# Two attentions and two expert layers on one core: norms, divisions, weights and roots in another order, second attention's sums in bf16 parts

**Trace summary.** One profiled execution on the slowest core, in us unless ns is written; L12 is line 12 of the kernel. 1 busy time (PEld: TensorE's weight loads), 2 busy tenths in 40 slices (PEclk: granted clock), 3 DMA queues, 4 the chain that ended last, 5 costly groups with the idle time before them and its releaser, 6 DMA issues.

```text
span 383.6 us, 9620 instructions
## 1 busy us (share of the span) xinstructions
PE 326.1 (85%) x3696; PEld 275.2 (72%) x3725; DVE 232.0 (60%) x703; ACT 174.2 (45%) x454; POOL 221.6 (58%) x156
## 2 busy tenths in 40 slices
PE   7996788888699999988839999999998799788723
PEld 4875577776479999988715877888895788677711
DVE  2667737576475666666607817678787345767505
ACT  1153345454334444544412368777633466455410
POOL 0494555757449999999960007511445166966630
PEclk9998899999999999999986999999999999999955
DMA  8999900003105999996037400000001589887221
GB/s 283 424 398 404 378 3 3 29 2 92 48 28 170 357 376 357 376 362 230 19 110 270 172 0 2 0 2 2 29 29 36 164 265 320 295 284 231 61 68 55
DMA packets 27045, 64.57 MB, mean 168 GB/s; under 512 B 3392, under 2 KB 8960, under 8 KB 24320
## 3 DMA queue, kind: packets, MB, share of 16 engines
q1 hardware_dynamic: 25472, 59.89, 43.9%
q0 software_dynamic: 1536, 4.20, 3.5%
HBM read 54.70 MB, written 9.37 MB: 167 GB/s over the span
## 4 chain that ended last, share of the span: by engine, by line
PE 47%; POOL 17%; DVE 15%; ACT 7%; issue 7%; DMA 4%; another core or an unknown queue 3%; SPq 1%; POOLq 0%; DVEq 0%
POOL area_q L1287 9%; POOL area_w L1300 6%; PE ps L1538 4%; PE ps L1755 3%; PE ps L1550 3%; PE ps L1524 3%; PE ps L1049 3%; PE ps L1051 2%; PE ps L1050 2%; DMA wslot<-blob_dram 2%; PE ps L1401 2%; PE ps L624 2%; PE ps L577 2%; DVE xn L286 1%
## 5 line engine op out<-in xcount | busy, mean ns | idle before, releaser
L1049 PE MATMUL ps<-xeT,wslot 128*128 128x0 bf16 (+1 forms) x384 | 69.3, 221 | 7.9 <-DVE hid L1161 5.1
L1050 PE MATMUL ps<-xeT,wslot 128*128 128x0 bf16 (+1 forms) x384 | 69.0, 221 | 0.0
L1300 POOL TENSOR_TENSOR area_w<-wslot 128x2048 bf16<-128x2048 f32 (+2 forms) x18 | 51.0, 2842 | 11.7 <-DMA wslot<-blob_dram 11.7
L1287 POOL TENSOR_TENSOR area_q<-wslot 128x2048 bf16<-128x2048 f32 x16 | 57.4, 3602 | 0.5 <-DMA wslot<-blob_dram 0.5
L1287 POOL TENSOR_TENSOR area_w<-wslot 128x1024 bf16<-128x1024 f32 x16 | 30.0, 1893 | 41.3 <-DVE area_q L1443 32.2
L1161 DVE TENSOR_TENSOR hid<-ps,hid 128x160 bf16<-128x160 f32 x112 | 35.1, 320 | 25.1 <-ACT hid L1118 24.1
L1051 PE MATMUL ps<-xeT,area_q 128*128 128x0 bf16 (+1 forms) x256 | 45.6, 221 | 0.0
L1049 PEld LDWEIGHTS ps<-xeT,wslot 128*128 128x128 bf16 x384 | 37.5, 98 | 10.5 <-DVE hid L1161 5.9
L1049 PE MATMUL ps<-hid,wslot 128*128 128x0 bf16 (+1 forms) x224 | 39.9, 221 | 0.8 <-POOL area_w L1300 0.7
L1051 PE MATMUL ps<-hid,area_w 128*128 128x0 bf16 (+1 forms) x224 | 39.9, 221 | 0.0
L1050 PE MATMUL ps<-hid,wslot 128*128 128x0 bf16 (+1 forms) x224 | 39.9, 220 | 0.0
(11 more groups left out here) (242 smaller groups left out, 952.5 us busy)
## 6 DMA issues: line engine op xcount, KB each, us to landing
wslot<-blob_dram SPq DMA_DIRECT2D x32, 1024.0 KB, 7.5
wslot<-blob_dram SPq DMA_DIRECT2D x16, 512.0 KB, 5.7
slots_dram<-hid SPq DMA_DIRECT2D x8, 544.0 KB, 11.6
xe<-slots_dram SPq DMA_DIRECT2D x14, 128.0 KB, 4.4
slots_dram<-ye SPq DMA_DIRECT2D x14, 128.0 KB, 4.5
area_x<-x_dram SPq DMA_DIRECT2D x4, 384.0 KB, 5.9
area_w<-wq_dram SPq DMA_DIRECT2D x1, 1024.0 KB, 8.8
area_w<-wk_dram SPq DMA_DIRECT2D x1, 1024.0 KB, 10.8
```

What stands on the lines that cost most here:

```text
L1049: nc.tensor.matmul(out, w_high[:, s, high_at:high_at + P], x_high, start=first, stop=False)
L1050: nc.tensor.matmul(out, w_high[:, s, high_at:high_at + P], x_low, start=False, stop=False)
L1287: nc.gpsimd.tensor_tensor(half_of(w_low1[L][:, s, :], L, half), half_of(wslot[:, s, :], L, half), half_of(w_high[:, s, :], L, half), ALU.s ...
L1300: ins = nc.gpsimd.tensor_tensor(w_low2[:, s, part], wslot[:, s, both], w_high[:, s, both], ALU.subtract)
```

**Old kernel.**

| | us |
|---|---|
| median of 3 runs (387.28 to 389.4) | 388.42 |
| the profiled execution's own time | 385.81 |
| its span | 383.6 |
| PE busy | 326.1 (85%) |
| DVE busy | 232.0 (60%) |
| POOL busy | 221.6 (58%) |
| ACT busy | 174.2 (45%) |

**Computes.**

```python
h = tok(x, weight)
h = h + attn0(layernorm(h), Wq, Wk, Wv, Wo)     # tanh clamp, softmax
h = h + ffn0(layernorm(h), gate, w1, w2, w3)    # 8 experts, top 2
h = h + attn1(layernorm(h), wq, wk, wv, wo, rf)
h = h + ffn1(layernorm(h), Wg, alpha, ln_w, ln_b, fc1_w, fc1_b, fc2_w, fc2_b)

# attn1, per head
phi = lambda x: concat([cos(x @ rf.T), sin(x @ rf.T)]) * exp(-sum(x * x) / 2) / sqrt(m)
KV, K_sum = phi(K).T @ V, sum(phi(K))
out = (phi(Q) @ KV / maximum(phi(Q) @ K_sum, 1e-6)) @ wo.T
```

**Modification.** In the first attention the norms of tiles 2 and 3 are refined and applied by GpSimd, and the low half of the values is subtracted behind the division of the odd group. The query, key and value weights are loaded in two halves each. In the second attention the sums are three bf16 products; GpSimd makes the low parts of kernel and values, and its splits of the second layer's weights are placed between them. The last sums of a tile stand ahead of the angles, and the division stands between the two roundings of a step. The roots for the second gates are computed at once, behind the first rows of the first expert. Scatters and the last norms are interleaved otherwise. Five filling matmuls are added in the second layer's first expert, and `low_second_half` splits the second weights in two pieces in both layers (with the signal after the second). The new views `am_high`, `vs_high` are every second bf16 of `am` and `vs1`, `am_low` and `vs_low` lie in a free part of `area_a`. The core of the diff:

```diff
@@ -303,31 +310,17 @@
             refine(nc.vector, newton[:, 0, :], st.step, t, st.step)
             norm_apply(nc.vector, t, src, dst, done)
-        def outer_roots(dve, st, part, w, ready):
-            v, y, x = outer_var[:], outer_rstd[:], outer_work[:]
-            if part == 0:
-                st.step(nc.vector.tensor_scalar(w, mv[:, :, 1], *ONCE, ALU.add, ALU.mult))
-                st.step(nc.vector.tensor_scalar(y.bitcast(I32), w.bitcast(I32), -0.5, float(RSQRT_MAGIC),
-                                                ALU.mult, ALU.add))
-                nc.vector.tensor_copy(v, w).then_inc(ready, 1)
-            elif part == 1:
-                st.step(nc.vector.tensor_tensor(w, y, y, ALU.mult))
-                st.step(nc.vector.tensor_tensor(w, w, v, ALU.mult))
-                nc.vector.scalar_tensor_tensor(y, w, -3.0, y, ALU.add, ALU.mult).then_inc(ready, 1)
-            elif part == 2:
-                st.step(nc.vector.tensor_tensor(w, y, y, ALU.mult))
-                st.step(nc.vector.tensor_tensor(x, w, v, ALU.mult))
-                st.step(nc.vector.scalar_tensor_tensor(w, x, -40.0 / 3.0, x, ALU.add, ALU.mult))
-                nc.vector.scalar_tensor_tensor(y, w, 80.0, y, ALU.add, ALU.mult).then_inc(ready, 1)
-            else:
-                st.step(nc.vector.tensor_tensor(w, m8[:, :, 0], m8[:, :, 1], ALU.subtract))
-                st.step(nc.vector.tensor_tensor(gap[:], w, y, ALU.mult))
-                dve.sem_inc(gap_ready, 1)
-                dve.sem_inc(ready, 1)
+        def outer_roots(st):
+            v, y, w = outer_var[:], outer_rstd[:], outer_work[:]
+            st.step(nc.vector.tensor_scalar(v, mv[:, :, 1], *ONCE, ALU.add, ALU.mult))
+            st.step(nc.vector.tensor_scalar(y.bitcast(I32), v.bitcast(I32), -0.5, float(RSQRT_MAGIC), ALU.mult, ALU.add))
+            st.step(nc.vector.tensor_tensor(w, y, y, ALU.mult))
+            st.step(nc.vector.tensor_tensor(w, w, v, ALU.mult))
+            st.step(nc.vector.scalar_tensor_tensor(y, w, -3.0, y, ALU.add, ALU.mult))
+            st.step(nc.vector.tensor_tensor(w, y, y, ALU.mult))
+            st.step(nc.vector.tensor_tensor(w, w, v, ALU.mult))
+            st.step(nc.vector.scalar_tensor_tensor(w, w, -40.0 / 3.0, w, ALU.add, ALU.mult))
+            st.step(nc.vector.scalar_tensor_tensor(y, w, 80.0, y, ALU.add, ALU.mult))
         ln_done = [sem(f"ln_done{n}") for n in range(4)]
@@ -723,11 +716,14 @@
             nc.vector.tensor_tensor(xnT_parts[:, t, 1], ps[:, T_BANK, 0:D].rearrange("p (k n) -> p k n", k=KD),
                                     xnT_parts[:, t, 0], ALU.subtract).then_inc(T_taken[0], 1)
-        def norm_pool(pool, own, t):
-            pool.wait_ge(outer_guess, t + 1)
+        def norm_pool(pool, own, t, which=1):
+            if which == 0:
+                pool.wait_ge(guess_ready, t + 1)
+            else:
+                pool.wait_ge(outer_guess, t + 1)
             refine(nc.gpsimd, newton[:, 1, :], own.step, t, own.step)
-            norm_apply(nc.gpsimd, t, h, xn, ln_done[1])
+            norm_apply(nc.gpsimd, t, h, xn, ln_done[which])
         def probs_low_pool(pool, n):
@@ -747,20 +746,28 @@
         def attn0_dve(dve, st):
             causal = const[:, C_CAUSAL:C_CAUSAL + P].unsqueeze(1).unsqueeze(1).to_broadcast([P, 2, 2, P])
+            def fill_low_dve(step, t, g):
+                fill = FILL[step, t, g]
+                dve.wait_ge(fill_taken, fill + 1)
+                src = ps[:, 1 + fill % 2, :]
+                if step == "v":
+                    high, low = (v0_parts[t % 2][:, i, 8 * g:8 * g + 8, 0:DH0] for i in range(2))
+                    src = src.rearrange("p (a b) -> p a b", b=DH0)
+                else:
+                    high, low = (oT_parts[:, i, 4 * g:4 * g + 4, :].rearrange("p c t -> p (c t)") for i in range(2))
+                nc.vector.tensor_tensor(low, src, high, ALU.subtract).then_inc(fill_low, 1)
+            behind = None
             for step, t, g in order0():
                 n = 4 * t + g
                 if step == "xT" and t:
                     low_rows0_dve(dve, t)
+                elif step == "v" and (t, g) != (0, 0):
+                    behind = t, g
                 elif (step, t, g) in LOWS:
-                    fill = FILL[step, t, g]
-                    dve.wait_ge(fill_taken, fill + 1)
-                    src = ps[:, 1 + fill % 2, :]
-                    if step == "v":
-                        high, low = (v0_parts[t % 2][:, i, 8 * g:8 * g + 8, 0:DH0] for i in range(2))
-                        src = src.rearrange("p (a b) -> p a b", b=DH0)
-                    else:
-                        high, low = (oT_parts[:, i, 4 * g:4 * g + 4, :].rearrange("p c t -> p (c t)") for i in range(2))
-                    nc.vector.tensor_tensor(low, src, high, ALU.subtract).then_inc(fill_low, 1)
+                    fill_low_dve(step, t, g)
                 elif step == "score":
                     dve.wait_ge(exp_ready, n + 1)
                     if n >= 2:
@@ -776,6 +783,9 @@
                     nc.vector.tensor_tensor(on[:, 4 * g:4 * g + 4, :], o[:, :, 0:DH0],
                                             rc[:, g % 2, :].unsqueeze(2).to_broadcast([P, 4, DH0]),
                                             ALU.mult).then_inc(o_taken, 1)
+                    if behind is not None and g % 2:
+                        fill_low_dve("v", *behind)
+                        behind = None
                 elif step == "out" and g == 1:
                     dve.wait_ge(wo_full[0], t + 1)
                     nc.vector.tensor_tensor(h[:, t, :], h[:, t, :], ps[:, 0, 0:D], ALU.add).then_inc(wo_taken[0], 1)
@@ -786,7 +796,8 @@
                     norm_stats(dve, st, t, h, outer_guess)
                 elif step == "norm":
                     dve.wait_ge(emb_h, t + 1)
-                    norm_tile(dve, st, t, h, xn, ln_done[0])
+                    norm_stats(dve, st, t, h, guess_ready)
+                    st.guesses += 1
                 elif step == "logit":
                     choose_dve(dve, st, 0, t)
                 elif step == "apply":
@@ -1021,18 +1032,14 @@
                 dve.wait_ge(last_high_ready, 2 * m.layer + n + 1)
                 nc.vector.tensor_tensor(low[0:count], rows, high[0:count], ALU.subtract).then_inc(last_low_ready, 1)
-        def rows_out_dve(dve, m, n, s, out_free, st=None, part=None):
+        def rows_out_dve(dve, m, n, s, out_free):
             R = m.rows
             dve.wait_ge(m.z_full, n + 1)
             dve.wait_ge(m.stored[s], out_free)
             ins = nc.vector.tensor_copy(ye[:, s, 0, :], ps[:, 6, 0:D])
             if R > P:
                 ins = nc.vector.tensor_copy(ye[0:CT, s, 1, :], ps[0:CT, 6, D:2 * D])
-            if part is None:
-                ins.then_inc(m.z_taken, 1)
-            else:
-                st.step(ins)
-                outer_roots(dve, st, part, ps[:, 6, 0:NT], m.z_taken)
+            ins.then_inc(m.z_taken, 1)
@@ -1189,6 +1196,8 @@
             more = overflow(pe, L)
             pe.wait_ge(cnt_ready[L], 2)
             split_first_pe(pe, m, 0, 0, before=False, narrow=False)
+            if L == 1:
+                busy_pe(5, 5)
             turn_rows(1, 1)
             pe.wait_ge(T_taken[ROUTE_NORM[L]], NT + 1)
             split_second_pe(pe, m, 0, 0, narrow=False)
@@ -1239,17 +1248,21 @@
             def rows_of(n, rows=next_rows):
                 split_rows_in_dve(dve, m, n, n % 2, vec[:, n, :], rows)
-            def rows_out(n, part=None):
-                rows_out_dve(dve, m, n, n % 2, 32 * (n // 2) + 32, st, part)
+            def rows_out(n):
+                rows_out_dve(dve, m, n, n % 2, 32 * (n // 2) + 32)
             cols_dve(L)
             rows_of(0, first_rows)
+            if L == 1:
+                outer_roots(st)
+                gaps_dve(st, outer_rstd)
             split_hidden_dve(dve, m, 0)
             rows_of(1)
             for n in range(1, E - 2):
                 split_hidden_dve(dve, m, n)
                 rows_of(n + 1)
-                rows_out(n - 1, n - 2 if L == 1 and n >= 2 else None)
+                rows_out(n - 1)
             split_hidden_dve(dve, m, E - 2, lambda: rows_out(E - 3))
             rows_of(E - 1)
             rows_out(E - 2)
@@ -1453,7 +1471,12 @@
             for n in range(4 * NT):
+                ends = n % 4 == 2 and n >= 6
+                if ends:
+                    yield "sums", n - 3
                 yield "angles", 2 * n
+                if ends:
+                    yield "divide", (n - 6) // 4
                 yield "angles", 2 * n + 1
                 if n == 4 * NT - 1:
                     yield "onT", NT - 2
@@ -1461,10 +1484,8 @@
                 yield "sin", 2 * n + 1
                 if n == 0:
                     yield "values", 0
-                if n >= 3:
+                if n >= 3 and not ends:
                     yield "sums", n - 3
-                if n % 4 == 2 and n >= 6:
```

(82 more changed lines are left out.)

**Predicted.** The prediction took TensorE to bound both attentions, amid waits that other engines make. It summed 388.4 - 8 - 6 - 1 - 3.5 = 370 and predicted 370.5 us, range 363 to 379.

**Effect.** Run time went down by 5.0%.

The changed kernel takes 372.4 us (median of 10 runs, 366.35 to 377.31) against 388.07 us of the kernel before on the same chips: ratio 0.9504, 95% interval 0.945 to 0.9558. The medians differ by 15.7 us; every ratio here leaves out a kernel's slow executions, which the medians count, and by the ratio the gain is 17 to 21 us. The profiled execution took 370.02 us, its span is 368.2 us.

The account below looks back on a forecast made before the run.

Parts of the forecast that it names:

- three large terms: The gains counted for the first attention (8 us), the second attention (6 us) and the second experts (3.5 us).
- The first attention, forecast 8 us: TensorE's waits of 5.4 and 5.6 us there, 11 in all, would shrink by 8 us, a little from the clock.
- The loads by halves: Loading first-attention weights by halves should bring nothing, since GpSimd waits there for TensorE, not for the DMA.
- The second attention, forecast 6 us faster: bf16 sums take 9 us off TensorE; ScalarE's 2.5 and VectorE's 2.7 us a step leave 6 us of gain.
- a longer end: Behind the second attention's last kernel, the added GpSimd subtraction costs about half a microsecond.
- a step of slack: In the second attention, GpSimd's added subtraction of about 1.05 us has a step to spare, except behind the last kernel.
- The way to the other side: Second attention: GpSimd falls behind and holds VectorE's small operations, 16 steps lengthen over 1 us each: 392 us; slower, 0.03.
- The second experts, forecast 3.5 us for the roots: TensorE's waits of 2.2, 1.2 and 0.9 us behind VectorE's roots; moved into the first expert, they give 3.5 us.
- an earlier scatter: One scatter of the last four moves ahead of the final wait and gives 1.3 us.

**Why the time came out as forecast, and its terms did not.**

The forecast was 370.5 us and the time is 372.4, against 388.07 before. The direction and the size are right, but of its three large terms only the first was about right; the two others erred by some 10 and 5 us in opposite directions. The main cause of the gain is the first attention: its two moves alone brought the kernel from 390.12 to 377.63 us.

**The first attention, forecast 8 us: 10.2 in the trace.** TensorE had waited 5.4 us for the output's division while VectorE was held in the last operation of two norms (3.14 and 2.50 us for one that takes 0.41 when free), and 5.6 us more because the low part of the values stood ahead of the division. With these two moves alone, the norms of tiles 2 and 3 to GpSimd and the low part behind the division, the ratio was 0.972 (0.965 to 0.980). Which of the two moves gives how much was not tried. The 10.2 us are the difference of two executions. In a second kernel with the old code here it took 111.0 us up to the first experts, not 113.1, and the new code took 101.4 to 103.1 in six, so the term is 8 to 12 us and the forecast lies at its lower end. GpSimd found room for the norms, and the first experts, in which it is busy for 82 of 88 us, grew by 0.4 us only. The loads by halves were called worthless. With them TensorE waits 1.6 to 2.7 us for constants, which it does in none of the kernels that load the weights whole; but the kernels with halves reach the first experts after 101.4 to 103.1 us and the one with whole loads and the same two moves after 102.7, so no cost in time is shown either.

**The second attention, forecast 6 us faster, less half a microsecond for a longer end: 4.2 us slower, from 67.7 to 71.9 us. This is the step that failed.** The matmuls did what was expected: a step's sums keep TensorE busy for 0.46 us instead of 1.07, and what follows them can start 0.32 us after their first matmul instead of 0.91. The kernels tried afterwards divide the 4.2 us into three parts.

- With everything changed but the sums still in float32, the stage took 69.4 us: 1.7 us more than before, from the new places of steps, weight splits and scatters. The order of steps alone is not the cause (71.1 us with the old one and bf16 sums, 71.9 with the new); which of the others is stays open.
- With bf16 matmuls and no subtraction by GpSimd (the low part is left out of the sums) it took 65.4 us, 4.0 us less. This is what the matmuls alone give; the forecast said 6.
- With the 16 subtractions as well, the changed kernel, it took 71.9 us, 6.5 us more.

So the main error was to count GpSimd's subtraction of 1.05 us a step as free because it "has a step of slack". It has, as a step on TensorE's path; but while GpSimd works, some of VectorE's small operations stand still. In the trace after, the second operation of a division starts at 250.71 us and takes 0.40, the fourth at 251.44 and takes 0.69 in place of 0.17, and it ends at 252.13, when GpSimd's subtraction (251.06 to 252.09) is over. The first operation, which reads PSUM, and the third, a reciprocal, took their usual 0.17 and 0.25 us although GpSimd was at work (start, us, engine, line, operation):

```profile
250.71 0.40 DVE L1661 TENSOR_SCALAR dn<-dn 128x16 f32<-128x16 f32 x1
251.15 0.25 DVE L1662 RECIPROCAL dn<-dn 128x16 f32<-128x16 f32 x1
251.44 0.69 DVE L1663 TENSOR_TENSOR dn<-dn,qks 128x16 f32<-128x16 f32 x1
```

```profile
251.06 1.03 POOL L1611 TENSOR_TENSOR area_a<-area_q 128x512 bf16<-128x512 f32 x1
```

Four kinds of such operations, 20 in all, take 9.9 us over the stage; with float32 sums, where GpSimd subtracts nothing there, they take 5.1. Behind a late division wait the next tile's sums, and behind the second rounding, which now stands behind the division, the sine: it waits 11.1 us for VectorE, and 8.0 where nothing is subtracted. TensorE then idles in gaps, of 1.4 and 1.0 us before two tiles' first sums and of 2.1 us before the last sums of all, for GpSimd's subtraction, and its granted clock falls to 0.88 over the last 42 us of the stage (between 2.4 and 1.2 GHz, that is a quarter of the time at the lower one, some 5 us of work by my estimate). With float32 sums it stays at 1.00. With bf16 sums and no subtraction it is 0.95 over the last 36 us, so not all of the fall is the subtractions' doing.

The trial that decides between the two ways in which a subtraction can cost: with the sums' wait for the low part taken out but the subtraction left, the stage stayed long (74.1 us); with the subtraction taken out as well it fell to 65.4 us and the time by 8.5 us, from 369.12 to 360.57. So what costs is that VectorE is held, and not that the sums wait for GpSimd. The way to the other side that the forecast named, GpSimd holding VectorE's small operations, did come; it had counted over 16 us for it together with the weight splits, and the subtractions cost 6.5.

The Trainium skill, on the page "SBUF — State Buffer", section "SBUF: two separate sides", says that VectorE and GpSimd share a pair of ports as an exclusive lock that is held for a whole instruction, taken by VectorE operations in a two-port mode or, against a GpSimd operation that reads SBUF, with two inputs in SBUF. The trace agrees, with 0.69 us for an operation of 0.17 with two inputs in SBUF that ended 0.04 us after GpSimd's. The same hold explains the norm's 3.14 us in the first attention, which ended 0.15 us after a GpSimd operation of 3.60 us.

**The second experts, forecast 3.5 us for the roots and 1.3 for an earlier scatter: 9.3 us, of which 5.9 up to the last expert's second product.** The roots in VectorE had made TensorE wait 2.2, 1.2 and 0.9 us, 4.3 together, and no such wait is left; the rows that the second expert waits for come 1.2 us sooner. That these two make up the 5.9 us is a reading of the traces. With the roots alone moved the ratio was 0.976 (0.966 to 0.986), a gain, but too wide to size it, and its one trace, of the longest of its four executions, is hardly shorter from the first rows on (some 87 us against 87.7). The filling matmuls and the split of the second weights had no run of their own.

What was not seen are 3.4 us in the tail, from the last expert's second product to the end: 23.9 us before, 20.5 after, with the same instructions. Before the change ScalarE stood idle for 4.5 and 5.4 us ahead of its last two activations, at 365.33 and 371.11 us, though TensorE's last product for them ended at 363.07 us. In the four kernels in which GpSimd's first gather started 0.8 to 1.0 us ahead of ScalarE's tanh for the gates the tail is 23.8 to 24.1 us; in the five in which it started 0.4 to 1.1 us behind, 17.3 to 20.7. With one wait added to the kernel before, so that the gathers start behind the tanh, the tail fell to 17.3 us and the time to 377.85 us against 387.18 (ratio 0.976, 0.968 to 0.985). The order does not remove all of it: in the changed kernel and the three others that start the gathers 0.4 to 0.8 us behind the tanh, ScalarE still idles 2.9 to 5.3 us before its last activation with no releaser in the trace. In the changed kernel the gathers start 0.8 us behind the tanh although nothing in the change orders them: they wait for the last store of rows, and the first gather came 3.7 us after that store's issue (345.66 to 349.33) where it had been 2.2 us (357.33 to 359.53). Why the store landed later is open, and so is by what path a gather holds ScalarE.

The sum thus came out right by luck: the second attention was put 10 us too low, against 2 us too few for the first attention and 5 for the second experts, 3.4 of which lie in an order of two engines that the change never set.

**What to carry to other kernels.**

Before a subtraction is given to an idle GpSimd, look at what VectorE does at that time: slack on the path of the new operation isn't enough, since VectorE's operations that work in SBUF alone may stretch to the end of GpSimd's. Give GpSimd work where VectorE reads PSUM, or keep VectorE's serial chains of small operations out of its time. Where an engine idles for microseconds with its operands ready and no releaser in the trace, compare the order in which other engines' indirect DMAs start; one wait in the right place took 6.6 us off the tail here.

**What the runs showed of the hardware.**

- Twelve bf16 matmuls of 17 columns start within 0.28 us (252.73 to 253.01) and keep TensorE busy for 0.46, the eight float32 passes of the same sums for 1.07 us.
- A VectorE operation of 0.17 to 0.41 us was stretched to 0.69, 2.50 and 3.14 us and ended 0.04 to 0.15 us after a GpSimd operation. The roundings, which read PSUM beside SBUF, took 682 ns on average before and after alike, and a reciprocal in SBUF 0.25 us.
- ScalarE stood idle 4.5 and 5.4 us with no releaser when GpSimd's gathers had begun 1.0 us before its tanh; 0.7 us for TensorE and 3.1 us with no releaser when they began 0.8 us after it; and 0.7 and 1.8 us, both for TensorE, when they began 1.1 us after it. One transfer of the instruction queue falls into the first idle stretch of before (361 to 365 us). The Trainium skill, "Runtime: NRT & Kernel Launch", section "Instruction fetch mechanics", says that each engine's instruction memory is refilled in blocks of 16 KiB, which is the size of the transfers on that queue (0.38 MB in 23); that a late refill is the cause is not shown by any run here.
